# Weights on two queues, an earlier memset and one value matmul per block pair in an attention set-up

## The chip, the core and the metric

The kernel runs on one core of a Trainium2 chip. TensorE (PE), VectorE (DVE), ScalarE (ACT), GpSimd (POOL) and SyncE (SP) each work through an instruction list of their own and wait for one another by semaphores; SyncE and ScalarE also issue DMA transfers. The metric is device time in microseconds (us) of the whole program; less is better.

## The reference

The input `x` is 8 images of 64 channels and 56 x 56 points. The program runs four stages one behind the other: a gated 3x3 unfolding, a state-space scan in two directions, causal attention, and a mixture of experts. The change is in the attention, of which the reference computes:

```python
h = _rmsnorm(x, ln1_w)          # x: layer norm of the stage before, 8 images, 3137 tokens, 64 channels
q = (h @ wq.T).reshape(Bx, Tx, NH, HD)      # 4 heads of 16
k = (h @ wk.T).reshape(Bx, Tx, NKV, HD)     # 2 key/value heads, each for two query heads
v = (h @ wv.T).reshape(Bx, Tx, NKV, HD)
q = q * cos + _rotate_half(q) * sin         # and k likewise
# causal softmax(q k^T / 4) v, joined heads times wo, plus the residual
```

## The kernel before

An image is 3200 tokens (3137 and padding): `NB` = 25 blocks of 128. They lie in two halves of 13 and 12 blocks (`HALF` = 13). The transposed, normed image is kept in `T` as 13 slots of 128 columns: slot `m` holds block `m` in partitions 0 to 63 and block 13 + m in partitions 64 to 127. The weights are laid out to match: `w_qk` and `w_v` have one version for each half, with zeros in the other half's 64 partitions. A projection of either half therefore reads all 128 partitions of a slot and gets its own half only.

**Set-up.** SyncE loads the first image in two pieces (L1342), then the weights by 16 small transfers (`load`, L1345), all onto the semaphore `weights_in`; ScalarE issues the identity (L1646), three constants (L1648) and, behind its first square (L1657), two rotation tables of 1200 KB (L1731). VectorE clears `raw` and `raw_o` before the weights may land there (`su_dve`), takes the sums of the two halves (`first_moment`, L1769), clears the value tiles, takes the sums of squares, and waits for TensorE's transposes of the weights (L1423 to L1426), which wait for `weights_in`. It scales them (L1784 to L1786), writes ones into two rows of the keys, `KS[0][96:98]` (L1913), and copies the transposed blocks (`first_t`, L1894). GpSimd norms half 0, then half 1 (`first_norms_of`, last step L1979). TensorE turns blocks (`turn_half`, L1441; four tasks T0 to T3 for half 0, U0 to U3 for half 1) and projects queries and keys (`project_half`, L1450; tasks Q0, R0, Q1, ...; R is the rotated part). VectorE multiplies by the rotation tables (L1903), GpSimd adds (L1988), and ScalarE and GpSimd split each sum into three bfloat16 parts. SyncE stacks query parts into `QS` (`stack_part`, L1330), ScalarE key parts into `KS` (L1335). When half 0 is stacked, TensorE runs 100 tiles of row maxima (`tile`, L1509; VectorE reduces them, L1830), and between tiles 4 to 28 one value matmul each (`value`, L1460).

**Loop.** Each image has 184 steps (`s`), grouped in 7 query blocks `j` of 512 tokens. In a step TensorE computes transposed scores for two heads (L1531), ScalarE their exponentials (L1699), TensorE the product with the values (L1552) and about two maxima tiles for later blocks. Seven of the eight images also prepare the next one at fixed steps: turns at 42 to 48, projections Q and R at 59 to 97, and values at steps 99 (V0) and 101 (V1). All preparation goes through one PSUM bank, `MI`; every task waits until the one before it has been read (`mi_r`). An f32 matmul with f32 weights shows as two passes in the profile. V0 takes blocks 0 to 15, V1 blocks 16 to 24:

```python
for n in range(VCUT * i, min(VCUT * i + VCUT, NB)):
    half, m = n // HALF, n % HALF
    o = (n - VCUT * i) * NKV * D
    mm = pe.matmul(MI[:, o:o + NKV * D], T[:, m, :], w_v[:, half, :], start=True, stop=True)
```

VectorE copies them into `V` a step later (`take_v`, L1813). SyncE stacks the parts of half 0 from step 83 and those of half 1 from step 103 on, 36 issues each, the second when GpSimd has finished the last of the seven groups (`r_pool`). Behind them in SyncE's list stand the two transfers of the row maxima (`maxima`, L1373 and L1374, step 113), for which TensorE waits at the start of block 5, step 120 (`m_in`). The denominators of block 4 follow at step 124 (`sums`, L1560), the output projection by `out_proj` (L1566).

Of the kernel before, what the change touches and what calls it, by code (L numbers as in the profile page):

```python
# [1061 lines left out]
def attn_phase(nc, d):  # L1062
# [9 lines left out]
    NB = LT // P  # L1072
    HALF = (NB + 1) // 2
    D = 16
    NH, NKV = 4, 2
# [96 lines left out]
    NTR = (HALF + 3) // 4  # L1172
    VCUT = 16


    def prep_tasks():
        out = []
        for half, groups in ((0, range(4)), (1, range(4, NG))):
            out += [(f"{'TU'[half]}{i}", 1) for i in range(NTR)]
            out += [x for g in groups for x in ((f"Q{g}", 1), (f"R{g}", 1))]  # L1180
        return out + [("V0", 1), ("V1", 1)]

    def image_tasks(last):
        out = []
        for j in range(NJ):
            for e in range(NS[j]):
                s = SOFF[j] + e
                if j > 0 and e == 4:
                    out.append((f"DEN{j - 1}", W[j - 1] // P))
                if j > 0 and e == PROJ_AT:  # L1190
                    out.append((f"PROJ{j - 1}", 1))
                if not last:
                    for i in range(NTR):
                        if s == TR0 + 2 * i:
                            out.append((f"T{i}", 1))
                    for g in range(NG):
                        if s == QK0[g]:
                            out.append((f"Q{g}", 1))
                        if s == QK0[g] + 2:
                            out.append((f"R{g}", 1))  # L1200
                    for i in range(2):
                        if s == V0 + 2 * i:
                            out.append((f"V{i}", 1))
                if e == MTS[j] and not (last and j == NJ - 1):
                    out.append((f"MT{(j + 1) % NJ}", 2))
        return out + [(f"DEN{NJ - 1}", W[NJ - 1] // P), (f"PROJ{NJ - 1}", 1)]
# [31 lines left out]
    with ExitStack() as ctx:  # L1238
# [83 lines left out]
        def pro_bank(t):  # L1322
            return (MI, ST[0])[t.w % 2]

        def stack_part(queue, par, half, a, rows, done):
# [6 lines left out]
            else:  # L1332
                for kv in range(NKV):
                    r = (NH + kv) * D
                    queue.dma_start(KS[par][D * a:D * a + D, kv, t0:t0 + n],  # L1335
                                    parts[half][KPART[a]][r:r + D, 0:n]).then_inc(done, 16)

        with nc.Block() as block:
            @block.sync
            def _(sp):  # L1340
                for h, (a, z) in enumerate(HALVES):
                    sp.dma_start(X0[:, a:z, :], h2r[a * P:z * P, :].rearrange("(n p) c -> p n c", p=P)).then_inc(half_in[h], 16)  # L1342

                def load(dst, src):
                    sp.dma_start(dst, src).then_inc(weights_in, 16)  # L1345
                sp.wait_ge(su_dve, 1)
                for half in range(2):
                    cols = slice(64 * half, 64 * half + 64)
                    load(raw[0:64, 0, half, cols], d["L0_ffn_wq"])
                    load(raw[64:96, 0, half, cols], d["L0_ffn_wk"])  # L1350
                    load(raw[0:64, 1, half, cols], d["wq_rotated"])
                    load(raw[64:96, 1, half, cols], d["wk_rotated"])
                    load(raw[0:32, 2, half, cols], d["L0_ffn_wv"])
                    load(ln1[64 * half:64 * half + 64, :], d["L0_ffn_ln1_w"].rearrange("(c a) -> c a", a=1))
                for h in range(NH):
                    load(raw_o[:, 32 * h:32 * h + D], d["L0_ffn_wo"][:, D * h:D * h + D])

# [62 lines left out]
            def _(pe):  # L1420
# [31 lines left out]

                def value(n):
                    i = n // VCUT
                    t = Task("pro", 0, f"V{i}")
                    if n % VCUT == 0:
                        open_first(t)
                    half, m = n // HALF, n % HALF
                    o = (n - VCUT * i) * NKV * D
                    mm = pe.matmul(pro_bank(t)[:, o:o + NKV * D], T[:, m, :], w_v[:, half, :], start=True, stop=True)  # L1460
                    if n % VCUT == VCUT - 1 or n == NB - 1:
                        mm.then_inc(mi_w, 1)
# [17 lines left out]
                def values(t, where, i):  # L1480
                    open_task(t, where)
                    for n in range(VCUT * i, min(VCUT * i + VCUT, NB)):
                        half, m = n // HALF, n % HALF
                        o = (n - VCUT * i) * NKV * D
                        mm = pe.matmul(MI[:, o:o + NKV * D], T[:, m, :], w_v[:, half, :], start=True, stop=True)
                    mm.then_inc(mi_w, 1)
# [143 lines left out]
                for at, (j, n) in enumerate(LEAD_TILES):  # L1630
                    tile(0, 0, j, n)
                    if FIRST_V <= at < FIRST_V + NB:
                        value(at - FIRST_V)
                    if at == FIRST_MT:
                        turn_max(Task("pro", 0, "MT0"), "pro", 0, 0, 0)
# [9 lines left out]
            def _(act):  # L1645
                act.dma_start(ident[:], d["ident"]).then_inc(weights_in, 16)  # L1646
                for dst, name in ((identb, "ident_bf16"), (mask_q, "mask_queries"), (den_sel, "sum_selector")):
                    act.dma_start(dst[:], d[name]).then_inc(consts_in, 16)  # L1648
# [105 lines left out]
            def _(dve):  # L1754
# [25 lines left out]
                first_moment(0, 1)  # L1780
                first_moment(1, 1)
                dve.wait_ge(su_pe, 1)
                dve.wait_ge(weights_in, WEIGHTS)
# [25 lines left out]

                def take_v(t, par, i):  # L1810
                    dve.wait_ge(mi_w, t.made)
                    a, z = VCUT * i, min(VCUT * i + VCUT, NB)
                    dve.tensor_copy(V[par][:, a:z, :, 0:D],  # L1813
                                    MI[:, 0:(z - a) * NKV * D].rearrange("p (n k e) -> p n k e", k=NKV, e=D)).then_inc(mi_r, 1)

# [38 lines left out]
                def image(b, par, where, pair):  # L1854
# [4 lines left out]
                    for j in range(NJ):  # L1859
                        for e in range(NS[j]):  # L1860
# [3 lines left out]
                            if not last:  # L1864
# [3 lines left out]
                                for i in range(2):  # L1868
                                    if s == V0 + 2 * i + 1:
                                        take_v(Task(where, b, f"V{i}"), 1 - par, i)  # L1870
                            if e == MTS[j] + 1 and not (last and j == NJ - 1):
# [33 lines left out]

                def first_v(i):
                    t = Task("pro", 0, f"V{i}")
                    dve.wait_ge(mi_w, t.made)
                    a, z = VCUT * i, min(VCUT * i + VCUT, NB)
                    dve.tensor_copy(V[0][:, a:z, :, 0:D],  # L1910
                                    pro_bank(t)[:, 0:(z - a) * NKV * D].rearrange("p (n k e) -> p n k e", k=NKV, e=D)).then_inc(mi_r, 1)

                dve.memset(KS[0][96:98], 1.0)  # L1913
                for half, groups in ((0, range(4)), (1, range(4, NG))):
# [9 lines left out]
                for at, (j, n) in enumerate(LEAD_TILES):  # L1924
                    tile(0, 0, j, n)
                    if at == FIRST_V + VCUT:
                        first_v(0)
                    if at == FIRST_V + NB:
                        first_v(1)
                    if at == FIRST_MT + 2:  # L1930
# [812 lines left out]
```

## Time and profile before

| | us |
|---|---|
| median of 3 runs | 7006.05 |
| lowest, highest | 7003.57, 7009.19 |
| profiled execution, its own time | 7014.46 |
| its span | 7012.7 |
| TensorE busy | 6299.5 |
| VectorE busy | 5615.6 |
| ScalarE busy | 4039.5 |
| GpSimd busy | 3341.3 |

The span runs from the first to the last instruction of the profiled execution, which is one execution with the profiler on. Busy times are sums over all four stages, whose limits differ; the attention begins at 3343.5 and ends near 5893. A busy TensorE need not be at its peak, since the ends of matmuls are modelled.

### The profile page before, as it was taken

Reading aid. Unit: us, or ns where it says so; the run is one execution under the profiler, and the core shown is the slowest. Engines: PE = TensorE matmul, PEld = TensorE weight load, DVE = VectorE, ACT = ScalarE, POOL = GpSimd, SP = SyncE. Lnnn points to the kernel's source line nnn. Section 1 sums busy time; section 2 is a strip of 40 time slices with the busy share of each in tenths; the row PEclk is TensorE's granted clock in tenths of the full one; section 3 lists DMA queues with packets and bytes.
Section 4 is the critical chain, followed back from the end, with each engine's and each line's share of the span. In section 5 each row is a group of like instructions: output and inputs, shape, how many; then the busy total and the mean of one; then the engine's idle time right before and its main releaser. Section 6 shows DMA issues by size and latency. Waiting matters only on the chain. (4 is left out here: it accounts for less than half of the span.)

```text
span 7012.7 us, 111965 instructions
## 1 busy us (share of the span) xinstructions
PE 6299.5 (90%) x31868; PEld 2781.5 (40%) x31868; DVE 5615.6 (80%) x8107; ACT 4039.5 (58%) x6177; POOL 3341.3 (48%) x3035
## 2 busy tenths in 40 slices
PE   7887888888888888888799999999999998999999
PEld 3333444444444444444333333333333333333333
DVE  3338999999999999999688887878888884666666
ACT  4446666666666666664166656665665665544444
POOL 2117888888888888888232221313222211111111
PEclk9999999999999999999699999999999999999999
DMA  6615555555555555555210101011010100000000
GB/s 110 89 38 188 203 203 198 201 198 200 199 202 199 199 199 201 198 201 174 49 26 10 25 10 24 18 21 24 11 25 9 24 5 18 19 19 18 18 18 14
DMA packets 383655, 667.32 MB, mean 95 GB/s; under 512 B 251746, under 2 KB 261674, under 8 KB 382858
## 3 DMA queue, kind: packets, MB, share of 16 engines
q1 hardware_dynamic: 375442, 642.85, 29.6%
q0 software_dynamic: 3840, 12.85, 1.2%
q10 hardware_dynamic: 3768, 4.56, 0.3%
q8 instruction: 257, 4.21, 0.3%
q14 instruction: 348, 2.85, 0.1%
HBM read 591.38 MB, written 38.85 MB: 90 GB/s over the span
## 5 line engine op out<-in xcount | busy, mean ns | idle before, releaser
L1699 ACT ACTIVATE at_E<-at_ST 128x512 f32<-128x512 f32 (+3 forms) x2944 | 1402.1, 551 | 923.5 <-PE at_ST L1531 919.9
L1032 POOL TENSOR_TENSOR mb_hc<-mb_hs,mb_cs 128x785 f32<-128x785 f32 x1024 | 1744.1, 1713 | 354.5 <-DVE mb_hs L967 343.7
L1830 DVE TENSOR_REDUCE at_pm<-at_MX 128x1 f32<-128x512 f32 (+2 forms) x2688 | 1621.9, 651 | 246.4 <-PE at_MX L1509 201.9
L729 PE MATMUL mb_PY<-mb_hc,mb_ident 128*128 128x512 f32 (+1 forms) x4096 | 1511.3, 498 | 0.0
L967 DVE TENSOR_TENSOR_SCAN mb_hs<-mb_dA,mb_carry,mb_PB 128x785 f32<-128x785 f32 x576 | 1065.5, 1850 | 90.6 <-DVE mb_PB L951 25.4
L1509 PE MATMUL at_MX<-at_KS,at_QS 96*128 96x512 bf16 (+2 forms) x2688 | 1028.0, 386 | 53.0 <-DVE at_pm L1830 43.1
L729 PEld LDWEIGHTS mb_PY<-mb_hc,mb_ident 128*128 128x128 f32 x4096 | 733.6, 191 | 621.4 <-issue 528.2
L1531 PE MATMUL at_ST<-at_QS,at_KS 98*128 98x512 bf16 (+3 forms) x3488 | 934.1, 333 | 16.9 <-ACT at_E L1699 8.8
L951 DVE TENSOR_TENSOR mb_PB<-mb_du,mb_PB 128x785 f32<-128x785 f32 x768 | 739.6, 963 | 68.4 <-PE mb_PB L716 56.3
L1552 PE MATMUL at_PO<-at_E,at_V 128*32 128x512 f32 (+3 forms) x6976 | 723.6, 501 | 20.3 <-ACT at_O L1706 16.0
L868 ACT ACTIVATE mb_dA<-mb_dt,mb_a_neg 128x785 f32<-128x785 f32 x768 | 697.4, 941 | 16.5 <-DVE mb_hs L967 11.3
L716 PE MATMUL mb_PB<-mb_bc,mb_sel 96*128 96x512 bf16 (+1 forms) x1536 | 385.8, 334 | 314.8 <-DVE mb_hs L967 302.1
L868 ACT ACTIVATE mb_PB<-mb_dt,mb_a_neg 128x785 f32<-128x785 f32 x256 | 234.9, 918 | 734.7 <-DVE mb_hs L967 733.8
L2059 POOL TENSOR_TENSOR at_pad<-at_half_neg 128x1 f32<-128x1 f32 x400 | 77.1, 193 | 1088.2 <-ACT at_E L1699 1076.7
L2530 DVE TENSOR_TENSOR mo_hh<-mo_S,mo_H 128x1024 f32<-128x1024 f32 x300 | 365.8, 1220 | 251.3 <-PE mo_H L2317 169.5
L1509 PEld LDWEIGHTS at_MX<-at_KS,at_QS 96*128 96x128 bf16 x2688 | 273.7, 102 | 692.2 <-DVE at_pm L1830 512.6
L2412 ACT ACTIVATE mo_S<-mo_H 128x1024 f32<-128x1024 f32 x300 | 306.9, 1023 | 386.8 <-PE mo_H L2304 382.9
L1026 POOL TENSOR_TENSOR mb_dBs<-mb_du,mb_bs 128x785 f32<-128x785 f32 x256 | 472.7, 1847 | 0.1
L1531 PEld LDWEIGHTS at_ST<-at_QS,at_KS 98*128 98x128 bf16 x3488 | 314.7, 99 | 371.4 <-ACT at_E L1699 172.9
L2596 POOL TENSOR_TENSOR mo_mean<-mo_ssum,mo_eps 128x4 f32<-128x4 f32 x50 | 10.1, 202 | 752.7 <-DVE mo_ssum L2457 752.7
L967 DVE TENSOR_TENSOR_SCAN mb_hs<-mb_dA,mb_PB 128x785 f32<-128x785 f32 x192 | 343.8, 1791 | 12.5 <-ACT mb_dA L868 1.8
L967 DVE TENSOR_TENSOR_SCAN mb_hs<-mb_PB,mb_carry,mb_dBs 128x785 f32<-128x785 f32 x192 | 351.0, 1828 | 0.0
(302 smaller groups left out, 8559.4 us busy)
## 6 DMA issues: line engine op xcount, KB each, us to landing
mb_cs<-scratch_bc_rows SPq DMA_DIRECT2D x512, 785.0 KB, 4.2
mb_bs<-scratch_bc_rows SPq DMA_DIRECT2D x256, 392.5 KB, 4.3
tok_img<-in_x_dram SPq DMA_DIRECT2D x16, 784.0 KB, 13.9
at_QS<-at_parts SPq DMA_DIRECT2D x192, 52.0 KB, 2.2
at_QS<-at_parts SPq DMA_DIRECT2D x192, 48.0 KB, 2.1
mo_x<-scratch_x SPq DMA_DIRECT2D x50, 128.0 KB, 2.4
mo_h<-scratch_h SPq DMA_DIRECT2D x50, 128.0 KB, 2.4
mb_G<-scratch_g_rows SPq DMA_DIRECT2D x32, 197.2 KB, 5.6
```

What stands on the lines that cost most here:

```text
L716: mm = pe.matmul(PB[n % 2][:, lo:hi], sel[:, n, :], bc[u % 2][:, lo:hi], start=True, stop=True)
L729: mm = pe.matmul(PY[:, lo:hi], ident[:], hc[n % KB][:, lo:hi], start=False, stop=n == S - 1, skip_group_check=True)
L868: act.activation(dst, dt[k][:], ACT.Exp, scale=a_neg[k][:, n:n + 1]).then_inc(dA_r, 1)
L951: dve.tensor_tensor(PB[n % 2][:, 0:N], du[u % 2][:], PB[n % 2][:, 0:N], ALU.mult).then_inc(dB_r, 1)
L967: dve.tensor_tensor_scan(hs[n % KB][:], *terms, 0.0 if u < 2 else carry[k][:, n:n + 1], ALU.mult, ALU.add).then_inc(h_r, 1)
L1026: pool.tensor_tensor(dBs[at % 2][:], du[u % 2][:], bs[at % 2][:], ALU.mult).then_inc(dBs_r, 1)
L1032: pool.tensor_tensor(hc[n % KB][:], hs[n % KB][:], cs[:, n % KB, :], ALU.mult).then_inc(hc_r, 1)
L1509: mm = pe.matmul(MX[k][:, 0:w], QS[par][0:96, h, i * P:i * P + P], KS[par][0:96, h // 2, 512 * c:512 * c + w], start=True, stop=not diag)
L1531: mm = pe.matmul(dst, KS[par][:, kv, k * P:k * P + P], QS[par][:, h, a:a + w], start=True, stop=True)
L1552: mm = pe.matmul(PO[32 * h:32 * h + 32, oa:oz], V[par][:, k, kv, :], src[:, hh, a:z], start=k == 0, stop=k == min(4 * j + 3, NB - 1), skip ...
L1699: act.activation(E[(SOFF[j] + e) % 4][:, hh, a:z], ST[ring(par, 2 * (SOFF[j] + e) + hh, 2 * NSI)][:, a:z], ACT.Exp, scale=SC).then_inc(e_r, 1)
L1830: dve.tensor_reduce(pm[:, i % 4, h, c:c + 1], bank[:, 0:w], AX.X, ALU.max).then_inc(mx_r, 1)
```

## The change

Three edits. First, the 16 transfers of weights are split: SyncE issues those of half 0 and two of the four output parts, ScalarE those of half 1 and the other two, ahead of its constants. Second, VectorE's memset of `KS[0][96:98]` moves from behind the scaling of the weights to ahead of the wait for them. Third, values of both halves come from one matmul per slot, with all 64 columns of `w_v`: 13 matmuls per image for 25, V0 with 8 slots and V1 with 5. The results of the two halves then alternate in the bank, so VectorE takes each task in two copies, one per half, and a task counts two reads for one. In the set-up the same 13 matmuls stand between tiles 4 to 16.

```diff
-    VCUT = 16
+    VCUT = 8
...
-        return out + [("V0", 1), ("V1", 1)]
+        return out + [("V0", 2), ("V1", 2)]
...
-                            out.append((f"V{i}", 1))
+                            out.append((f"V{i}", 2))
...
+        def load_half(queue, half):
+            cols = slice(64 * half, 64 * half + 64)
+            for dst, src in ((raw[0:64, 0, half, cols], d["L0_ffn_wq"]), (raw[64:96, 0, half, cols], d["L0_ffn_wk"]),
+                             (raw[0:64, 1, half, cols], d["wq_rotated"]), (raw[64:96, 1, half, cols], d["wk_rotated"]),
+                             (raw[0:32, 2, half, cols], d["L0_ffn_wv"]),
+                             (ln1[64 * half:64 * half + 64, :], d["L0_ffn_ln1_w"].rearrange("(c a) -> c a", a=1))):
+                queue.dma_start(dst, src).then_inc(weights_in, 16)
+
+        def load_out(queue, h):
+            queue.dma_start(raw_o[:, 32 * h:32 * h + D], d["L0_ffn_wo"][:, D * h:D * h + D]).then_inc(weights_in, 16)
...
                 sp.wait_ge(su_dve, 1)
...
+                load_half(sp, 0)
+                for h in range(2):
+                    load_out(sp, h)
...
-                    for n in range(VCUT * i, min(VCUT * i + VCUT, NB)):
-                        half, m = n // HALF, n % HALF
-                        o = (n - VCUT * i) * NKV * D
-                        mm = pe.matmul(MI[:, o:o + NKV * D], T[:, m, :], w_v[:, half, :], start=True, stop=True)
+                    for m in range(VCUT * i, min(VCUT * i + VCUT, HALF)):
+                        o = (m - VCUT * i) * 2 * NKV * D
+                        mm = pe.matmul(MI[:, o:o + 2 * NKV * D], T[:, m, :], w_v[:].rearrange("p h n -> p (h n)"),
+                                       start=True, stop=True)
...
-                    if FIRST_V <= at < FIRST_V + NB:
+                    if FIRST_V <= at < FIRST_V + HALF:
                         value(at - FIRST_V)
...
                 act.dma_start(ident[:], d["ident"]).then_inc(weights_in, 16)
+                act.wait_ge(su_dve, 1)
+                load_half(act, 1)
+                for h in range(2, NH):
+                    load_out(act, h)
                 for dst, name in ((identb, "ident_bf16"), (mask_q, "mask_queries"), (den_sel, "sum_selector")):
...
                 first_moment(0, 1)
                 first_moment(1, 1)
+                dve.memset(KS[0][96:98], 1.0)
                 dve.wait_ge(su_pe, 1)
...
-                def take_v(t, par, i):
+                def take_v(t, bank, par, i):
                     dve.wait_ge(mi_w, t.made)
-                    a, z = VCUT * i, min(VCUT * i + VCUT, NB)
-                    dve.tensor_copy(V[par][:, a:z, :, 0:D],
-                                    MI[:, 0:(z - a) * NKV * D].rearrange("p (n k e) -> p n k e", k=NKV, e=D)).then_inc(mi_r, 1)
+                    for half in range(2):
+                        a, z = VCUT * i, min(VCUT * i + VCUT, (HALF, NB - HALF)[half])
+                        both = bank[:, 0:(z - a) * 2 * NKV * D].rearrange("p (n a k e) -> p n a k e", a=2, k=NKV, e=D)
+                        dve.tensor_copy(V[par][:, half * HALF + a:half * HALF + z, :, 0:D], both[:, :, half]).then_inc(mi_r, 1)
...
-                dve.memset(KS[0][96:98], 1.0)
```

## Rows read from the trace of the kernel before

**Rows 1.** Stretches: length, busy us of five engines (instructions), granted clock, DMA share, GB/s.
```profile
4900.00:5200.00 300.00, 283.79 (x1910) 112.31 (x1910) 247.54 (x423) 185.14 (x391) 76.28 (x139) 0.98 0.09 18
...
3364.80:3378.00 13.20, 7.95 (x34) 6.38 (x34) 8.35 (x8) 0.00 (x0) 8.09 (x8) 0.50 0.01 1
...
3424.50:3433.20 8.70, 8.70 (x46) 7.57 (x45) 7.21 (x15) 0.00 (x0) 0.00 (x0) 0.50 0.28 55
```
**Rows 2.** Timeline of the set-up, all engines; in brackets idle time and its releaser.
```profile
3345.98 0.80 SPq L1345 DMA_DIRECT2D at_raw<-in_L_ffn_wq_dram  x1
...
3350.84 0.90 ACT L1657 ACTIVATE at_X<-at_xn 128x832 f32<-128x832 f32 x1 [10.34 <-POOL at_xn L1963]
...
3354.46 0.96 DVE L1769 TENSOR_REDUCE at_stt<-at_X 128x13 f32<-128x832 f32 x1
...
3363.11 1.58 POOL L1979 TENSOR_TENSOR at_cen_pairs<-at_xn,at_stt 128x832 f32<-128x832 f32 x1
...
3364.87 0.42 PE L1423 MATMUL at_MI<-at_ident,at_raw 96*128 96x96 f32 x1 [24.95 <-DMA at_raw_o<-in_L_ffn_wo_dram]
...
3367.78 1.97 PE L1441 MATMUL at_MI<-at_ident,at_cen_pairs 128*64 128x128 f32 x8 [1.04 <-DVE at_w_o L1786]
...
3369.11 5.39 DVE L1913 MEMSET at_KS<- 2x6400 bf16 x1 [1.39 <-issue]
...
3371.80 1.47 POOL L1979 TENSOR_TENSOR at_cen_pairs<-at_xn,at_stt 128x768 f32<-128x768 f32 x1
...
3378.00 2.02 PE L1450 MATMUL at_MI<-at_T,at_w_qk 64*96 64x512 f32 x2 [0.35 <-DVE at_T L1894]
```
**Rows 3.** The same timeline: first addition, query stacking, first maxima tile.
```profile
3382.53 1.26 POOL L1988 TENSOR_TENSOR at_qk<-at_t 96x512 f32<-96x512 f32 x1 [9.25 <-DVE at_t L1903]
...
3393.76 31.57 SPq L1330 DMA_DIRECT2D at_QS<-at_parts  x42
...
3411.15 0.59 PE L1502 MATMUL at_MX<-at_mask_q,at_identb 128*128 128x512 bf16 x1 [10.05 <-issue]
```
**Rows 4.** Timeline around V0 and V1 of the first image, with one output projection.
```profile
3645.60 3.76 PE L1485 MATMUL at_MI<-at_w_v,at_T 128*128 128x32 f32 x32
...
3649.61 0.69 DVE L1830 TENSOR_REDUCE at_pm<-at_MX 128x1 f32<-128x512 f32 x1 [3.52 <-PE at_MX L1509]
...
3650.01 0.63 PE L1509 MATMUL at_MX<-at_KS,at_QS 96*128 96x512 bf16 x1
...
3651.29 0.68 DVE L1813 COPY at_V<-at_MI 128x512 f32<-128x512 f32 x1
...
3653.64 2.19 PE L1485 MATMUL at_MI<-at_w_v,at_T 128*128 128x32 f32 x18
...
3655.67 0.38 PE L1509 MATMUL at_MX<-at_KS,at_QS 96*128 96x512 bf16 x1
...
3697.47 1.10 PE L1566 MATMUL at_MI<-at_w_o,at_Y 128*128 128x64 f32 x8
```
**Rows 5.** SyncE's queue behind them, and TensorE's wait at block 5.
```profile
3654.33 2.41 SPq L1330 DMA_DIRECT2D at_QS<-at_parts  x4
...
3679.52 0.60 SPq L1374 DMA_DIRECT2D at_QS<-at_m  x1
...
3681.70 0.60 PE L1531 MATMUL at_ST<-at_QS,at_KS 98*128 98x512 bf16 x2 [1.80 <-DMA at_QS<-at_m]
```
**Rows 6.** Stretches from V0's first matmul to the next L1560, columns as in rows 1.
```profile
3645.60:3687.93 42.33, 39.86 (x255) 16.80 (x252) 30.36 (x51) 24.55 (x53) 6.67 (x18) 0.96 0.23 43
3952.73:3994.43 41.70, 39.86 (x254) 16.81 (x251) 30.35 (x51) 24.54 (x53) 6.67 (x18) 0.96 0.23 44
4260.73:4307.58 46.85, 46.18 (x254) 19.68 (x251) 30.44 (x51) 24.85 (x53) 6.66 (x18) 0.82 0.21 39
...
5185.56:5230.78 45.22, 44.55 (x254) 19.27 (x251) 30.41 (x51) 24.75 (x53) 6.67 (x18) 0.85 0.21 41
5495.64:5536.57 40.93, 40.16 (x255) 16.39 (x252) 30.29 (x51) 24.52 (x53) 6.67 (x18) 0.96 0.24 44
```

## Prediction before the change was run

> **What bounds the kernel now.** I first read busy time over a stretch of the attention loop: TensorE 284 of 300 us, VectorE 248, ScalarE 185 [rows 1]. TensorE sets the pace there, so work taken from it counts, unless a wait takes its place. Then the timeline of the set-up [rows 2, 3]: who waits for what, in order. Then the value instructions V0 and V1 of the first image with the engines beside them [rows 4], SyncE's queue behind them [rows 5], and the stretch from V0's first matmul to the next denominator matmul (L1560), for the seven images that prepare a following one [rows 6].
>
> Set-up: TensorE sat 24.95 us until the last weight transfer (raw_o) landed, and began at 3364.87, though the first image half was normed by GpSimd only at 3363.11 + 1.58 = 3364.69. It turned the first blocks at 3367.78, but VectorE, in its order, cleared key rows for 5.39 us (3369.11 to 3374.50) and copied only then; the first projection ran at 3378.00 [rows 2]. Two things late in a row, and the second is the longer.
>
> Loop: V0 is 32 passes of TensorE in 3.76 us, V1 18 in 2.19; VectorE idles 3.52 us behind V0 [rows 4]. The granted clock in [rows 6] is 0.96 in four images, 0.82, 0.82 and 0.85 in three: with levels 1 and 0.5 (2.4 and 1.2 GHz) that is about 3.4, 17, 17 and 13.6 us at the low level. In the first image it lies behind V0: a maxima matmul of 512 columns takes 0.63 there and 0.38 behind V1 [rows 4].
>
> **Part by part.**
>
> *Weights on two queues.* Sixteen issues on SyncE become eight there and eight on ScalarE, at 0.62 each (four in 2.41, [rows 5]): from 3345.98 both end near 3351. The three constants follow on ScalarE, about 1.9, so its first square starts near 3352.9 instead of 3350.84 and ends at 3353.8. VectorE reads it at 3354.46, as it does now [rows 2]: 0.7 to spare, cost nothing. If ScalarE's issues and SyncE's held each other up entirely (16 x 0.62, then the constants), the square would start at 3357.8 and the norms come 4.2 late. SyncE and ScalarE issue side by side in the stacking and SyncE's 42 take 31.57 (0.75 each [rows 3]), much nearer to the free end. The loads of the rotation tables go out 2 us later, and are not needed before the first projection, some 20 us on. All weights are now issued before those loads; I let them land by 3356. Even as late as now less the 5 us of issuing, 3359.8, they would be early enough (below).
>
> *Key rows set while they load.* The 5.39 moves into VectorE's wait, behind its two last moments (0.96 each from 3354.46): it runs to about 3361.8. The scaling of the weights comes behind it; now transposes and scaling together take 3364.87 to 3367.78, 2.91, and the transposes will be done, so it ends before 3364.69 (from 3359.8 too: 3362.7). The norms then set the start. T0 and T1 (eight passes each, 1.97 with the last one's end, about 1.75 apart) end at 3368.2, the copies keep up, and from the first copy's end to the first projection it is 2.8 as now (3378.00 - 3374.50, less a copy of 0.68 [rows 4]): 3371.0. **7.0 less.** The rest of the set-up follows as a chain: first addition 3382.53, queries stacked from 3393.76, first tile 3411.15 [rows 3]; GpSimd is free for it from 3371.80 + 1.47 = 3373.3 on, against 3375.5 needed. So all 7.0 arrive. If the clock rises earlier than now, another 2 at most.
>
> The memset now lies beside GpSimd's norms. GpSimd's product over 832 columns takes 1.58 at 3363.11 without it (1.90 ns a column), that over 768 columns 1.47 at 3371.80 beside it (1.91) [rows 2]: no price. The Trainium skill (SBUF — State Buffer, "SBUF: two separate sides") says that VectorE and GpSimd share one port pair, exclusive for a whole instruction; were a memset to hold it, the norms would wait 5.39 and the sum lose 5.4 of the 7.0. The trace shows no such hold here.
>
> *First values.* 13 instead of 25 between the first maxima tiles. VectorE is idle 8.70 - 7.21 = 1.5 us in the stretch where the last of them stand [rows 1]; that goes, against two more copies (0.68 each at most, [rows 4]) and wider passes in the first 13: **0.6 less** (bounds: 1.5 less, 1 more).
>
> *Values in the loop.* What does a 64-column pass cost? The output projection (L1566) has this form, 128x128 weights with 64 columns: eight passes in 1.10 us; V0 with 32 columns takes 3.76 for 32 [rows 4]. The 24 passes more cost 2.66, 0.11 each, if both kinds are alike; a pass twice as long would be the upper bound, and V0 then would gain nothing. So V0 becomes 16 passes, 2.0 us, and V1 10, 1.3: 1.8 and 0.9 less, while VectorE is idle. VectorE copies four pieces for two; a copy of all 512 columns is 0.68 [rows 4], so two more cost under 1.4 per image. Taken as nothing: behind them VectorE waits for TensorE and, in what follows, TensorE for SyncE.
>
> *The clock.* All seven V0 runs have low clock behind them; the first image's V1, 18 passes begun at the full clock, has no slow matmuls behind it. A new V0 is shorter than that V1. I take the falls as gone. Price: (46.85 - 42.0) / (17 - 3.4) = 0.36 us per us at the low level [rows 6].
>
> *What is late next.* TensorE then reaches block 5 earlier by 2.7 and the fall, but there it waits for the row maxima: already 1.80 us in the first image, until SyncE's two transfers, issued at 3679.52, have landed [rows 5]. They stand in SyncE's queue behind 36 stacking issues that start at 3654.33, when GpSimd has finished the last group, 8.7 us behind V0's start. That start moves only by V0's 1.8 plus some 0.5 for the slow matmuls between: to 6.4. From it to the denominator is 33.6 in the first image (42.33 - 8.73), and 32.2 in the shortest stretch (40.93) if it starts alike; I take 33.0. So every image's stretch becomes 6.4 + 33.0 = 39.4, bound by SyncE: less 2.9, 2.3, 2.5, 1.5 in the four short ones (one is not shown, between the others), 7.4, 7.4 and 5.8 in the long ones: **30 less**. If SyncE did not bind: up to 41. If the start moves by the 1.8 alone: 26.
>
> *The new stall* is 2 to 3 us where it was 1.8 at most. Behind its long wait in the set-up TensorE has the low clock (0.50, [rows 1]), so I put half of seven falls of 3.4 us at 0.36: **4 more**.
>
> Sum: -7.0 - 0.6 - 30 + 4 = -33.6. The profiled execution (7014.5, span 7012.7) would be 6981; it lies 8.4 above the median of the runs, 7006.05, which becomes **6972**.
>
> **Rivals.**
>
> A. The falls stay. The values are still a run of short passes; for it speaks that all seven falls follow V0 while TensorE is recorded as busy throughout. Then long images gain 2.7 each, short ones about 1.8 (SyncE's start moves by 1.8 alone): 15, and with the set-up 22.6: 6983. Against it: the V1 row. The Trainium skill (TensorE: Matmul & The Clock Gate, "Part 1") tells of a clock that activity releases and idleness throttles; read by busy time, that gives the values no part in the falls, and this rival's time. The trace has the falls at full recorded busy time.
>
> B. The set-up gains little: ScalarE's square late by up to 4.2, or the port pair held for 5.4. The 7.0 shrink to about 2: 6977.
>
> C. The loop's gain is hidden: the row maxima come no earlier than now because SyncE, GpSimd or the split before them does not move, and the long images are long for another reason. Set-up alone: 6998.
>
> D. Slower. The longer stall before block 5 drops the clock in every image, and it stays low. Price 0.36 per us, seven images: at 17 us each +43, against -37.6, 7011, no change; slower by over 0.2% from 20.5 us each; at 30 us each 7044. For it: three of the falls behind V0 last 13 to 17 us. Against: behind the stall stand long runs of wide matmuls, and the 1.80 wait of the first image has none of it.
>
> **How the numbers follow.** Forecast 0.62, A 0.13, B 0.10, C 0.06, D 0.09 (0.04 ending near no change, 0.05 slower). Forecast, A and B hold 0.85; other images' falls may shift by a few us with the new times, so the range is 6950 to 6992, from the 41 with the earlier clock to A with one more such shift. 0.2% (14 us) is about what tells a change from none here: faster 0.85, same 0.10 (C and part of D), slower 0.05.
>
> **What would show it.** First transposes of weights near 3354, T0 at 3364.8, no memset behind it, first projection near 3371, first tile near 3404. V0 16 passes in 2.0, V1 10 in 1.3, clock 1.0 behind them. Stretches of [rows 6] all near 39.4, with TensorE waiting 2 to 3 us for the row maxima in each. Stretches well below 38 would mean that SyncE does not bind; clock under 0.9 in them, rival A or D; a start of T0 after 3366, rival B.

## Result and the profile after

| kernel | median us | runs | ratio to the kernel before, 95% interval |
|---|---|---|---|
| before | 7011.57 | 17 | |
| changed | 6999.35 | 17 | 0.9981 [0.9974, 0.9989] |

The change saves 12 us, 0.11% to 0.26%. Forecast were 34 us less and 6972 us, with 6950 to 6992 as the range: wrong, by too large a gain. The kernel before is 7011.57 here, where the three runs known ahead had 7006.05.

The profiled execution of the changed kernel took 7004.24 us, span 7002.50, which is 10.2 less than the profiled execution before. Its set-up, from the timeline of all engines (idle time and its releaser in brackets):

```profile
3346.42 1.19 SPq L1353 DMA_DIRECT2D at_X<-scratch_h  x2
...
3355.54 0.90 ACT L1663 ACTIVATE at_X<-at_xn 128x832 f32<-128x832 f32 x1 [12.10 <-issue]
3355.96 0.42 PE L1425 MATMUL at_MI<-at_ident,at_raw 96*128 96x96 f32 x1 [13.10 <-DMA at_raw_o<-in_L_ffn_wo_dram]
...
3357.22 0.96 DVE L1775 TENSOR_REDUCE at_stt<-at_X 128x13 f32<-128x832 f32 x1
...
3360.43 5.39 DVE L1788 MEMSET at_KS<- 2x6400 bf16 x1 [1.39 <-issue]
...
3361.25 1.58 POOL L1971 TENSOR_TENSOR at_xn<-at_xn,at_stt 128x832 f32<-128x832 f32 x1
...
3367.60 1.94 PE L1443 MATMUL at_MI<-at_ident,at_cen_pairs 128*64 128x128 f32 x8 [9.77 <-POOL at_cen_pairs L1979]
...
3373.32 1.10 PE L1452 MATMUL at_MI<-at_T,at_w_qk 64*96 64x512 f32 x2 [0.56 <-DVE at_T L1902]
...
3404.08 0.59 PE L1504 MATMUL at_MX<-at_mask_q,at_identb 128*128 128x512 bf16 x1 [13.72 <-issue]
```

The attention began 2.96 us later than before (its first load at 3346.42, before at 3343.46), because the stages ahead of it, which the change does not touch, took longer in this execution, so times count from that load. TensorE has its weights 9.5 us behind it, where it waited for them until 21.4. The first projection comes 26.90 behind it instead of 34.54 and the first tile 57.66 instead of 67.69 [rows 2, 3]. The first pair of projections takes 1.10 where it took 2.02: the granted clock there is 1.00, before it was 0.50.

The values of the first image, SyncE's queue behind them and the wait at block 5 (timeline; answers to [rows 4, 5]):

```profile
3637.30 2.00 PE L1486 MATMUL at_MI<-at_w_v,at_T 128*128 128x64 f32 x16
...
3641.96 1.33 PE L1486 MATMUL at_MI<-at_w_v,at_T 128*128 128x64 f32 x10
...
3643.59 2.41 SPq L1330 DMA_DIRECT2D at_QS<-at_parts  x4
...
3667.55 0.64 SPq L1375 DMA_DIRECT2D at_QS<-at_m  x1
...
3670.07 1.03 PE L1533 MATMUL at_ST<-at_QS,at_KS 98*128 98x512 bf16 x2 [2.72 <-DMA at_QS<-at_m]
```

V0 takes 2.00 and V1 1.33 us, and SyncE starts 6.29 behind V0's start. TensorE then waits for the row maxima. The stretches from V0 to the denominators' matmul, now L1562 (windows; length, busy us of TensorE, weight loads, VectorE, ScalarE and GpSimd with instructions, granted clock, DMA share, GB/s; answers to [rows 6]):

```profile
3637.30:3679.81 42.51, 39.79 (x230) 14.61 (x227) 30.84 (x53) 24.64 (x53) 6.70 (x18) 0.88 0.23 43
3942.41:3984.42 42.01, 38.73 (x230) 14.46 (x227) 30.85 (x53) 24.65 (x53) 6.69 (x18) 0.92 0.23 44
4259.33:4297.68 38.35, 35.61 (x231) 13.91 (x227) 30.38 (x53) 24.33 (x53) 6.69 (x18) 1.00 0.25 48
...
sum 283.85, PE 263.93 PEld 99.39 DVE 214.61 ACT 171.52 POOL 46.86; mean PE 37.70 PEld 14.20 DVE 30.66 ACT 24.50 POOL 6.69
```

Before, the seven add up to 305.76, so 21.9 are gone. None has low clock behind V0 any more. But in five of the seven the clock falls in the wait at block 5 or right behind it (0.88 of 42.51 us is 10.2 us at the low level, 0.92 of 42.01 is 6.7). The two undisturbed stretches take 38.35 and 38.39, wait included. The length of the wait alone does not decide: the waits with a fall are 2.72, 3.29, 3.12, 2.94 and 1.65 us long, the two without one 2.07 and 2.12.

Had the gains of the set-up and of the stretches stayed, 33 us would be gone. The rest of the span shows where they went. An image change, from the transposition of the next image's first row maxima (L1492 before, L1494 now) to the next V0, holds the last 8 steps of an image and the first 99 of the next. There are six such windows. The second, the fourth and the sum of all six, first of the kernel before, then of the changed one:

```profile
4070.61:4260.73 190.12, 175.08 (x1130) 66.73 (x1130) 158.32 (x267) 113.05 (x238) 63.97 (x104) 0.96 0.10 20
...
4685.68:4878.60 192.92, 177.74 (x1130) 68.57 (x1131) 158.77 (x267) 113.26 (x238) 63.95 (x104) 0.95 0.10 20
...
sum 1128.18, PE 1050.17 PEld 403.05 DVE 950.46 ACT 677.45 POOL 383.67; mean PE 175.03 PEld 67.18 DVE 158.41 ACT 112.91 POOL 63.95
```
```profile
4060.59:4259.33 198.74, 179.64 (x1130) 69.61 (x1130) 158.96 (x267) 113.44 (x238) 64.15 (x104) 0.93 0.10 19
...
4681.38:4880.67 199.29, 179.61 (x1130) 69.57 (x1130) 158.82 (x267) 113.43 (x238) 64.12 (x104) 0.93 0.10 19
...
sum 1145.17, PE 1059.21 PEld 407.85 DVE 951.43 ACT 678.45 POOL 384.61; mean PE 176.53 PEld 67.97 DVE 158.57 ACT 113.08 POOL 64.10
```

| part of the span | before | after | difference |
|---|---|---|---|
| up to the attention's first load | 3343.46 | 3346.42 | +3.0 |
| from there to the first V0 | 302.14 | 290.87 | -11.3 |
| seven stretches from V0 | 305.76 | 283.86 | -21.9 |
| six image changes | 1128.18 | 1145.19 | +17.0 |
| from the seventh image change's start to the end | 1399.49 | 1402.21 | +2.7 |

With 0.3 in the parts between, that is the 10.2. Of the 17, 15.0 lie in the second and fourth change, where TensorE's loop of two images returns to its first instruction. TensorE's timeline at the second change, before and after; "issue" is idle time in which it waits for no engine and no transfer:

```profile
4086.62 0.66 PE L1566 MATMUL at_MI<-at_w_o,at_Y 128*128 128x64 f32 x2 [1.77 <-POOL at_Y L2050]
...
4090.39 0.61 PE L1509 MATMUL at_MX<-at_KS,at_QS 96*128 96x512 bf16 x1 [3.11 <-issue]
```
```profile
4080.24 0.41 PE L1568 MATMUL at_MI<-at_w_o,at_Y 128*128 128x64 f32 x2 [1.77 <-POOL at_Y L2050]
4084.45 0.60 PE L1511 MATMUL at_MX<-at_KS,at_QS 96*128 96x512 bf16 x1 [3.80 <-issue]
4089.23 1.01 PE L1533 MATMUL at_ST<-at_QS,at_KS 98*128 98x512 bf16 x2 [4.18 <-issue]
```

One wait before, two after: one maxima tile runs, and before the next score matmuls TensorE stands again for 4.18 us (5.17 at the fourth change). These two second waits are 9.4 of the 15.0; the rest goes with the clock, low for some 55 us in these two changes where it was some 34.

The end's +2.7 is the last stage's, the mixture of experts: from the attention's last matmul on it takes 1123.2 us where it took 1119.6, while the attention's rest is 0.9 shorter. VectorE idles there seven times, once per pass of its loop, for nothing that the profile shows (waits of VectorE; us in total, times, longest):

```profile
DVE mo_hh L2530 <- issue: 3.3, 7, 0.5
```

The kernel before has no such wait. VectorE's list changed too (two copies per value task); in the four kernels with the first values as before the stage takes 1119.2 to 1119.7, in the ten with the wide ones 1122.1 to 1123.8, each with this wait. That it has the cause of TensorE's second wait is not tested.

### The profile page after: what moved, and what is told of

Read it like the earlier page. It is cut to its first block and busy times, and to the rows that moved or that the text cites. A ratio compares the mean times of both kernels' runs of the same rounds, so it can differ in the third digit from the quotient of the medians.

```text
span 7002.5 us, 111597 instructions
## 1 busy us (share of the span) xinstructions
PE 6274.0 (90%) x31676; PEld 2755.0 (39%) x31676; DVE 5618.9 (80%) x8123; ACT 4040.9 (58%) x6177; POOL 3343.7 (48%) x3035
## 5 line engine op out<-in xcount | busy, mean ns | idle before, releaser
L1838 DVE TENSOR_REDUCE at_pm<-at_MX 128x1 f32<-128x512 f32 (+2 forms) x2688 | 1623.5, 651 | 238.1 <-PE at_MX L1511 191.9
L1533 PE MATMUL at_ST<-at_QS,at_KS 98*128 98x512 bf16 (+3 forms) x3488 | 935.2, 333 | 39.9 <-DMA at_QS<-at_m 17.9
L868 ACT ACTIVATE mb_dA<-mb_dt,mb_a_neg 128x785 f32<-128x785 f32 x768 | 697.4, 941 | 15.9 <-DVE mb_hs L967 11.3
L2596 POOL TENSOR_TENSOR mo_mean<-mo_ssum,mo_eps 128x4 f32<-128x4 f32 x50 | 10.2, 203 | 754.6 <-DVE mo_ssum L2457 754.6
```

The source lines that it names most:

```text
L868: act.activation(dst, dt[k][:], ACT.Exp, scale=a_neg[k][:, n:n + 1]).then_inc(dA_r, 1)
L1533: mm = pe.matmul(dst, KS[par][:, kv, k * P:k * P + P], QS[par][:, h, a:a + w], start=True, stop=True)
L1838: dve.tensor_reduce(pm[:, i % 4, h, c:c + 1], bank[:, 0:w], AX.X, ALU.max).then_inc(mx_r, 1)
```

## Experiments

Each was timed beside the kernel before on the same chip; a ratio is to that kernel. Lengths are from each kernel's one profiled execution.

**1. The set-up's two edits without the values.**

```diff
+                load_half(sp, 0)
...
+                act.wait_ge(su_dve, 1)
+                load_half(act, 1)
...
+                dve.memset(KS[0][96:98], 1.0)
                 dve.wait_ge(su_pe, 1)
```

> The kernel before with the weights on two queues and the key rows set early, and the values left at 32 columns and cuts of 16. Theory (the set-up keeps its gain to the end): the first projection of the set-up comes some 27 us after the attention's first load where before it took 34.5, the first value matmuls of the loop some 11 us earlier, and the time is 9 to 12 us under that of before; the falls of the clock at the first value matmuls stay, and the seven stretches from there to the sums of block 4 add up to about 305 us as before. Rival (the set-up's gain is given back, and what the changed kernel gained came from its value matmuls): within 4 us of the kernel before.

7000.64 us, 0.9981 [0.9972, 0.9989], some 13 us less. From the first load to V0 it is 291.81 us (before 302.14); the stretches add up to 303.2 and keep a fall behind V0 in six of seven. The set-up's gain reaches the end (13 us with an interval of 8 to 20, 10.3 in the trace up to V0) and is as large as that of the whole change. The rival falls.

**2. The values alone** (`VCUT = 8` and the matmuls of 64 columns, the set-up as before).

> The kernel before with the value matmuls of 64 columns and cuts of 8 alone; the set-up as before. Theory (22 us are won in the seven stretches and some 17 us lost again at the starts of the images): the stretches add up to about 284 us as in the changed kernel, where before they took 306, but the time is only 0 to 8 us under before. Rival (the image starts' loss was an accident of one execution, the stretches' gain stays): 18 to 24 us under before. Second rival (the changed kernel's whole gain is the set-up's, the loop gives nothing): stretches shorter, time within 2 us of before or above it.

7014.64 us, 0.9999 [0.9990, 1.0008]: nothing. Stretches 289.3, image changes 1137.7 with 199.0 and 193.5 at the two returns, both with a second instruction wait (5.22 and 5.02). Of the 16.5 that the stretches won, the image changes lose 9.5 and the end 4.3, as the theory said in kind; it had put the stretches at 284. The time alone would not tell the theory from the second rival.

**3. The row maxima ahead of the last stacking group** (SyncE, on the changed kernel).

```diff
-                                        if s == STACK0[half] + (3, 2)[half] * a:
+                                        if s == STACK0[half] + (3, 2)[half] * a + (half == 1 and a == 5):
```

> The changed kernel with SyncE's last stacking group of an image set behind the two transfers of the row maxima, one step later, so that these two pass six transfers less. Theory (the stall at block 5 and the clock falls behind it are SyncE's queue alone): no wait for the row maxima at block 5, no low clock there, seven stretches of about 36.3 us (254 us in all, 30 us less than in the changed kernel), and, if image starts stay as they are, 20 to 30 us less time than the changed kernel. Rival (what is won there is lost again at the image starts, where the clock falls as the image's beginning meets it): stretches as short, but less than 12 us of it in the time. Second rival (the wait moves to the next thing that is late): stretches not under 38 us.

6961.45 us, 0.9922 [0.9909, 0.9935], where the changed kernel has 0.9981. SyncE's queue and TensorE at block 5 (timeline), and the first and the last stretch with the sum (windows):

```profile
3658.94 0.64 SPq L1375 DMA_DIRECT2D at_QS<-at_m  x1
3659.62 0.60 SPq L1376 DMA_DIRECT2D at_QS<-at_m  x1
3660.27 2.45 SPq L1330 DMA_DIRECT2D at_QS<-at_parts  x4
3662.64 0.60 PE L1533 MATMUL at_ST<-at_QS,at_KS 98*128 98x512 bf16 x2
```
```profile
3632.76:3668.86 36.10, 35.43 (x230) 13.84 (x227) 30.27 (x53) 24.30 (x53) 6.67 (x18) 1.00 0.27 51
...
5444.85:5481.32 36.47, 35.79 (x231) 13.48 (x228) 30.21 (x53) 24.29 (x53) 6.67 (x18) 1.00 0.27 50
sum 253.10, PE 248.41 PEld 96.58 DVE 211.88 ACT 170.14 POOL 46.69; mean PE 35.49 PEld 13.80 DVE 30.27 ACT 24.31 POOL 6.67
```

All seven stretches run at the full clock without a wait, 31 us less than in the changed kernel; the ratios differ by 0.0059, some 41 us. The theory holds, and more arrives than the 20 to 30 it said: in the trace 4.6 of it is the stages ahead, shorter in this execution, and 6.8 the image changes. Both returns keep their second wait here (5.00 and 5.03).

**4. The wait filled, a block too late.** One maxima matmul was to be made thirteen times ahead of block 5, but the edit set it ahead of block 6:

```diff
-                                next_tile()
+                                next_tile(FILL if j == NJ - 1 and e == 0 and not last else 1)
```

> The changed kernel with one maxima matmul ahead of block 5 made thirteen times instead of once in seven images (twelve repeats of some 0.215 us, 2.6 us, each writing the same values again): TensorE works through the time in which it waited. Theory (the idle 2 to 3 us bring the clock's fall, not the work around it): no low clock behind it, seven stretches of 38 to 39 us (about 269 us in all, 15 us under the changed kernel), and the time up to 15 us under the changed kernel. Rival (the falls belong to the dense work of block 5 or come whatever TensorE did before): low clock there as often as now, stretches of 38 to 43 us, the time the same as the changed kernel's or a little above.

7007.70 us, 0.9993 [0.9985, 1.0002]. The wait stays (2.0 to 3.3 us) and so do falls behind it, in five of seven stretches (288.0 in all). It tests nothing of the idle time. It shows something else: seven times 2.6 us of work were added, 18 in all, and the image changes were 17 shorter (1127.9). At both returns they take 193.2 and 193.4, with two instruction waits as in the changed kernel's 199, and some 14 us at the low level in each for 27. So the low clock in an image change differs with the same work and the same waits; that it depends on when the change is reached is the likely reading, and not tested by itself.

**5. The loop moved eight matmuls on** (changed kernel; the first eight value matmuls ahead of the loop made twice).

```diff
+                    for _ in range(2 if m < 8 else 1):
                         mm = pe.matmul(pro_bank(t)[:, o:o + 2 * NKV * D], T[:, m, :], ...
```

> The changed kernel with the first eight value matmuls of the lead, ahead of the loop, each made twice (the same values again, 0.11 us each): TensorE's loop begins eight matmuls later in its instructions, and nothing in the loop is changed. In the kernel before and in the one with the set-up's edits alone, TensorE waits once for its own instructions at each of the loop's two returns (3.1 to 3.8 us), in the changed kernel and in the one with the value edit alone twice (3.3 to 3.8 and 4.2 to 5.2 us). Theory (the value edit took twelve matmuls out of the lead, and so set the loop's first instructions where a second load of instructions is needed right after the return): the second wait is gone, image starts at the two returns take 188 to 193 us where they took 199, and the time is 10 to 20 us under the changed kernel. Rival (the second wait comes from what the loop itself holds now, or from chance): it stays, and the time is that of the changed kernel to within 4 us.

6990.45 us, 0.9974 [0.9964, 0.9984]. The second change (timeline of TensorE):

```profile
4080.41 0.60 PE L1569 MATMUL at_MI<-at_w_o,at_Y 128*128 128x64 f32 x2 [1.76 <-POOL at_Y L2051]
...
4084.36 0.60 PE L1512 MATMUL at_MX<-at_KS,at_QS 96*128 96x512 bf16 x1 [3.35 <-issue]
```

The second wait is gone from both returns; the changes there take 192.7 and 189.7, all six 1131.0, 14 less than in the changed kernel. In time it is 5 (by the ratios) to 9 us (by the medians), less than the 10 to 20 expected: in the trace the way to V0 is 3.1 longer with the repeats and the stretches 1.1. Work was added, and the kernel became faster: the rival, a wait that belongs to the loop's content, falls.

**6. The same on experiment 3's kernel.**

> The same eight repeated matmuls on the kernel whose row maxima pass the last stacking group. Theory: the second wait at the two returns is gone there too, image starts of 188 to 191 us where 198.9 and 194.9 stood, and the time is 8 to 16 us under that kernel, some 6945 to 6953 us. Rival: no change to within 4 us of it, 6957 to 6965 us.

6954.83 us, 0.9923 [0.9909, 0.9936]. The second wait is gone (changes of 191.8 and 190.6), the profiled execution 9 us shorter, though the stages ahead took 5.4 longer in it, and the median 6.6 shorter; but the ratio is that of experiment 3. Whether the time gained is open.

**7. TensorE's loop written out, on experiment 3's kernel.**

```diff
-                with pe.Fori(0, B // 2 - 1) as i:
+                for i in range(B // 2 - 1):
```

> The kernel whose row maxima pass the last stacking group, with TensorE's own loop of three passes written out (the other engines keep theirs), so that TensorE's instructions never go back. Theory (both waits at the returns are loads of instructions that a return calls for): neither wait is there, all image starts take 183 to 188 us, and the time is 15 to 28 us under that kernel, some 6933 to 6946 us. Rival (TensorE waits there for another engine's return, as all of them loop): a wait of 3 us or more stays at the same two places, and the time is 6950 us or more.

6942.02 us, 0.9903 [0.9888, 0.9918], the fastest of all: 69 us under the kernel before and about 55 under the changed one (0.9903 to 0.9981). The second change has no instruction wait:

```profile
4060.92 0.41 PE L1568 MATMUL at_MI<-at_w_o,at_Y 128*128 128x64 f32 x2 [1.76 <-POOL at_Y L2050]
4061.17 0.38 PE L1511 MATMUL at_MX<-at_KS,at_QS 96*128 96x512 bf16 x1
4061.39 0.60 PE L1533 MATMUL at_ST<-at_QS,at_KS 98*128 98x512 bf16 x2
```

All six changes add up to 1114.4. The other engines still loop, so what TensorE waited for was its own return; what it does in that time no row shows.

**8. The wait filled in its place** (`j == NJ - 2` in experiment 4's edit).

> The changed kernel with one maxima matmul made thirteen times right before the wait for block 5's row maxima (the filling tried before came a block too late, behind that wait): TensorE works through most of the 1.7 to 3.3 us in which it waited. Theory (the idle stretch brings the clock's fall): no wait over 1 us left there, low clock behind it in at most two of seven images where it was five, seven stretches of 38 to 39.5 us (some 270 us in all, 14 us less than the changed kernel's). Rival (the falls belong to the work and not to the idle time): low clock in four or more images, stretches of 38 to 43 us. The time is no test here, since image starts answer to when they are reached.

6986.07 us, 0.9965 [0.9952, 0.9979], the longest stretch and the sum (windows):

```profile
5165.87:5205.75 39.88, 38.20 (x243) 14.99 (x239) 30.48 (x53) 24.32 (x53) 6.67 (x18) 1.00 0.25 46
...
sum 274.47, PE 267.07 PEld 104.55 DVE 213.09 ACT 170.25 POOL 46.67; mean PE 38.15 PEld 14.94 DVE 30.44 ACT 24.32 POOL 6.67
```

TensorE reaches the following work about as late as before, but busy; a wait of about 1.0 us is left in some. No stretch has low clock, against five of seven. So the falls come with the idle stretch, as in experiment 3, where it is gone without any work added. They cost what an undisturbed stretch does not: 283.9 less 7 x 38.4 is 15 us.

**9. The values alone, with the loop moved as in experiment 5.**

> The kernel before with the value edit and with the eight repeated value matmuls in the lead that move TensorE's loop. With the value edit alone the time did not change (ratio 0.9999). Theory (its gain in the stretches was eaten by the second instruction wait at the loop's two returns and the low clock around it): one instruction wait per return, image starts there of 188 to 193 us, and the time 6 to 16 us under the kernel before. Rival (the value edit is worth nothing even so, since its stall at block 5 costs what it saves): within 4 us of before.

7000.75 us, 0.9987 [0.9978, 0.9996], 10 us under before where experiment 2 had nothing. One instruction wait per return (3.05 and 3.38), changes there of 191.9 and 188.1.

**10. The values' wider matmuls ahead of the loop alone** (the kernel before; 13 matmuls of 64 columns instead of 25 between the first tiles, the loop untouched).

> The kernel before with the value matmuls of 64 columns in the lead alone, ahead of the loop: twelve matmuls fewer there, the loop's own instructions untouched. Theory (where the loop's first instructions stand decides): a second instruction wait of 4 to 5 us appears at both returns, image starts there take 193 to 199 us instead of 190 and 193, and the time is 5 to 16 us above the kernel before. Rival (the second wait belongs to the shorter loop): one wait of 3.1 to 3.8 us at each return as before, and the time within 4 us of it.

7020.20 us, 1.0013 [1.0003, 1.0023]: slower by 9 us. The second wait is there with the old loop (timeline of TensorE):

```profile
4088.09 0.41 PE L1567 MATMUL at_MI<-at_w_o,at_Y 128*128 128x64 f32 x2 [1.76 <-POOL at_Y L2052]
4091.82 0.60 PE L1510 MATMUL at_MX<-at_KS,at_QS 96*128 96x512 bf16 x1 [3.32 <-issue]
4097.20 1.01 PE L1532 MATMUL at_ST<-at_QS,at_KS 98*128 98x512 bf16 x2 [4.78 <-issue]
```

With experiments 5 and 9 this settles what brings the second wait: twelve matmuls less ahead of the loop bring it, eight more take it away, whatever the loop holds. All six kernels that loop with 13 matmuls there have it at both returns, none of the seven with 21 or 25. The 9 us are more than that wait: in the trace the way to V0 is 2.7 shorter and the stretches 7.7 (their falls were shorter in this execution), the image changes are 12.9 longer, 6.5 of it at the returns, and the end 3.4.

**11. Experiment 3's order on the kernel before.**

> The kernel before with the last stacking group set behind the transfers of the row maxima, and nothing else. Theory (there the wait at block 5 is at most 1.8 us and stands in the short images alone, while the falls behind the values hide it in the others): 0 to 8 us under before; the long stretches of 45 to 47 us stay. Rival (the late row maxima held the kernel before just as they hold the changed one): 20 us or more under before.

7007.06 us, 0.9995 [0.9986, 1.0004], no gain to be told. The waits for the row maxima are gone (before, three of 1.2 to 1.8 us), but the falls behind V0 stay in all seven stretches (clock 0.82 to 0.96), longer in sum in this execution, and the stretches add up to 312.0. The order paid only together with the new values; the rival falls.

**12. The weights on two queues alone.**

> The kernel before with its weights on two queues, and nothing else; the key rows are cleared where they were. Theory (each of the two set-up edits was costed by itself, but the weights' arrival decides: TensorE's transposes and VectorE's scaling of them, done early, let the clearing of the key rows run before the normed blocks are there): first projection 25 to 28 us after the attention's first load, as with both edits, and 10 to 15 us under before. Rival (the clearing, still in VectorE's order ahead of the first copies, holds these up as before): first projection at 31 us or more, and less than 7 us under before.

6998.11 us, 0.9980 [0.9972, 0.9989], 8 to 20 us less: the whole of the set-up's gain. The key rows are cleared where they were, but early (timeline):

```profile
3350.13 1.19 SPq L1353 DMA_DIRECT2D at_X<-scratch_h  x2
...
3359.49 0.42 PE L1425 MATMUL at_MI<-at_ident,at_raw 96*128 96x96 f32 x1 [12.91 <-DMA at_raw_o<-in_L_ffn_wo_dram]
...
3364.68 5.39 DVE L1919 MEMSET at_KS<- 2x6400 bf16 x1 [1.39 <-issue]
...
3370.99 1.94 PE L1443 MATMUL at_MI<-at_ident,at_cen_pairs 128*64 128x128 f32 x8 [9.63 <-POOL at_cen_pairs L1985]
...
3377.09 1.10 PE L1452 MATMUL at_MI<-at_T,at_w_qk 64*96 64x512 f32 x2 [0.56 <-DVE at_T L1900]
```

The clearing ends at 3370.07, 0.92 ahead of the first turns. From the first load to the first V0 it is 291.81 us, as with both edits. Moving the clearing added nothing.

## Why the prediction was wrong

Two steps failed, and a third, the set-up, was put too low. *First values* was put at 0.6 less, with bounds of 1.5 less and 1 more. Up to V0 the traces show 0.9 to 2.7 less, but the whole time of experiment 10 is 9 us more (2 to 16 by the interval): twelve matmuls less ahead of the loop bring a second wait at each return. The prediction priced the work of these matmuls and not their place in the instructions, and the sum had no term for the image changes and the end: +17.0 and +2.7 in the changed kernel's trace. *The new stall* was put at 4 us, half of seven falls of 3.4 at 0.36; the clock fell in five of seven, for 3.4 to 10.2 us each, and that cost 15 in the trace. Its own length was right: 1.65 to 3.29 us for 2 to 3.

*Weights on two queues* was put at nothing and *Key rows set while they load* at 7.0. Experiments 1 and 12 put the gain on the weights alone, and larger: 13 and 14 us in time (8 to 20 each), 10.3 up to V0 in both traces. The prediction's own times would have told it: the weights land at 3356, their transposes and scaling take 2.91, and the clearing in its old place, with 1.39 idle ahead of it and 5.39 of its own [rows 2], would end at 3365.7, before the first turns end (3364.8 + 1.97 = 3366.8). To the first projection the pair gave 7.6 for 7.0; the 7.0 set its 2.8 behind T1's end and not, as its own words say, behind the first copy's, which would have given some 7.8. From the first projection to the first tile another 2.4 came, with the granted clock at 0.81 for 0.65: 30.76 us for 33.15. At the first V0 it is 10.3 with the old values and 11.3 with the new, so up to 3.7 where 2 more were allowed for. ScalarE's first square ended at 3356.44, 0.78 ahead of VectorE's read, which stood 10.80 behind the first load (11.00 before): no delay. A step of GpSimd's norm beside the clearing took 1.58 at 3361.25, as the same step does without it in the kernel before, so the hold by a shared port pair does not appear here either.

*Values in the loop* and *The clock* held: 2.00 and 1.33 us for 2.0 and 1.3, a 64-column pass no dearer than one of 32, and no low clock behind any V0. Rival A falls. *What is late next* held in its mechanism: SyncE at 6.29 for 6.4, and a wait in every image; undisturbed stretches take 38.4 for 39.4. Stretches with the stall were to save 26; 21.9 was measured.

Rival C's 6998 is near the measured 6999, but not by its reason: the loop's gain was not hidden, it came and was spent at the returns and behind the stall. Rival D named the stall's falls rightly and put far too high a length on them: on average 5 us per image at the low level (some 34 in five stretches), not 17.

In time, the set-up gives 13 and the values nothing; with one instruction wait per return the values give 10 (experiment 9), and the whole gives some 54 once the stall is gone (experiments 3 and 6) and 68 with the loop written out besides (experiment 7). In the trace of experiment 9 the stretches take 21.7 less and the image changes 1.8; the way to V0, with the repeats, gives back 2.2 and the end 4.7, so 16.4 are left in one execution of each kernel, where the time shows 10 (3 to 15). Two things stay open: what TensorE does in the waits at a return, and when an image change meets a fall of the clock, by which the changes away from the returns took 183 to 189 us in the changed kernel.

## What to carry to other kernels

An edit that takes instructions out ahead of a loop moves the loop: look at the idle time that waits for nothing right behind each return, count the returns, and write the bounding engine's loop out if it pays. When work is taken from the engine that sets the pace, ask at once what queue feeds its next wait, and whether one step's order in that queue can be turned; here waits of 2.6 us on average cost another 2 each in the clock. Of two edits that remove two waits in one chain, cost each one without the other before adding them.

## What the hardware showed beside

At each return of its loop TensorE waited 3.05 to 3.89 us for nothing that the profile shows, in every kernel that loops, and 4.18 to 5.22 more in those with 13 value matmuls ahead of the loop; written out, it did not wait. The Trainium skill (Runtime: NRT & Kernel Launch, "Instruction fetch mechanics") says that a taken branch to instructions outside the blocks at hand has to fetch the target block first. The waits agree with that; that the second is the fetch of the following block is inferred from experiments 5 and 10, and not shown, as no row shows a fetch.

Filling TensorE's wait of 1.65 to 3.29 us with repeated matmuls took the falls of the clock away, though the wait's time was not saved (38.7 to 39.9 us per stretch, where undisturbed ones take 38.4; experiment 8). V0's f32 passes of 32 columns, recorded as busy throughout, had low clock behind them in all seven images of the kernel before ([rows 6]: clocks of 0.82 to 0.96), and in 33 of 35 over the five kernels that keep them; V0 in its new form had it in none of 63 over nine kernels. Why passes that are recorded as busy bring it no row shows.
